# A four-layer convolution network on eight cores: the schedule of layer 1's start and end, and the guard of a division in layer 3

## The edit

Layer 1: the row pair alone becomes the last but one unit (before the unit of rows 56 to 63), and `feeds` and the counts follow. ScalarE makes the copies of pieces 3 and 4 and the high parts of two weights between evictions, not ahead of them. Parts of the last convolution may begin one step later (`FROM`), leaks are issued one step later (`LEAK`). VectorE's last block sums come behind the statistics. `MOVED` is empty, so that `evict_filter` is called for no step. Layer 3: the guard against 0/0 is a bias of the root and an addend of the ratio, VectorE makes the ratio, the buffers are 4 deep (`NS`, `COS`), and the mode sums go to banks 0 and 1.

```diff
-    UNITS = [(TP * p, TP) for p in range(HR // TP)] + [(HR, 1)]
+    UNITS = [(TP * p, TP) for p in range(HR // TP)]
+    UNITS.insert(len(UNITS) - 1, (HR, 1))
...
-    FROM = 3
+    FROM = 4
+    LEAK = 2
+    MOVED = ()
...
-            return (c + 1) // 2
+            return max(p for p in range(NU) if UNITS[p][0] <= TR * c + TR and UNITS[p][0] + UNITS[p][1] > TR * c)
...
             exact(0)
             weight(0, W0, W0P)
-            for n in range(1, NPC):
-                exact(n)
-            weight(1, W3, W3P)
-            weight(2, WF, WFP)
+            exact(1)
+            exact(2)
             act.wait_ge(const_loaded, 16 * len(consts))
             for m in range(ALONE):
                 evict(m)
+                if m < 2:
+                    exact(3 + m)
                 if m == 2:
                     tap0(0)
+                    weight(1, W3, W3P)
+                if m == 3:
+                    weight(2, WF, WFP)
...
-                    if s == ends_at[p] + 1:
+                    if s == min(ends_at[p] + LEAK, len(plan)):
                         leaky(p)
...
-                    dve.wait_ge(conv0_ev, min(2 * p + 3, NT + 1))
+                    dve.wait_ge(conv0_ev, min((r0 + n) // TR, NT) + 1)
...
-            blocks(NT - 1)
             dve.wait_ge(out_ready, 2 * NT)
...
+            blocks(NT - 1)
             scale_shift(TT)
...
-UP = 2.0 ** 30
+UP = 2.0 ** 44
+TINY = 2.0 ** -100
+ROOT_TINY = 2.0 ** -50
...
-    NS = 3
+    NS = 4
+    COS = (2, 3, 6, 7)
...
                 if i >= 2:
-                    gate(pe, cos_read, i - 1, passed)
                     gate(pe, sin_sq, i - 1, passed)
+                if i >= len(COS):
+                    gate(pe, ratio_ready, i - len(COS) + 1, passed)
...
             def root(i):
-                act.wait_ge(guarded, i + 1)
-                nc.scalar.activation(RT[:, i % NS], SC[:, i % NS], ACT.Sqrt).then_inc(root_ready, 1)
-
+                act.wait_ge(square_sums, i + 1)
+                if i >= NS:
+                    act.wait_ge(ratio_ready, i - NS + 1)
+                nc.scalar.activation(RT[:, i % NS], SS[:, i % NS], ACT.Sqrt, bias=tiny[:, 0:1]).then_inc(root_ready, 1)
...
-            def guard(i):
-                dve.wait_ge(square_sums, i + 1)
-
-                v.scalar_tensor_tensor(SC[:, i % NS], SS[:, i % NS], 0.0, SS[:, i % NS], ALU.is_equal, ALU.add).then_inc(guarded, 1)
-                v.scalar_tensor_tensor(group(GY, i), SS[:, i % NS], 0.0, P[:, 2 + i % 2, :], ALU.is_equal, ALU.add
-                                       ).then_inc(cos_read, 1)
-
-            def invert(i):
+            def ratio(i):
                 dve.wait_ge(root_ready, i + 1)
                 v.reciprocal(RT[:, i % NS], RT[:, i % NS]).then_inc(inverse_ready, 1)
+                dve.wait_ge(inverse_ready, i + 1)
+                dve.wait_ge(second_done, i + 1)
+
+                v.scalar_tensor_tensor(group(GY, i), P[:, COS[i % len(COS)], :], ROOT_TINY, RT[:, i % NS], ALU.add, ALU.mult
+                                       ).then_inc(ratio_ready, 1)
...
-                if i == NG - 1:
+                if i == NG - 2:
                     spread(0)
                     spread(1)
-                guard(i)
-                if i >= 1:
-                    invert(i - 1)
-            invert(NG - 1)
+                ratio(i)
...
-            def ratio(i):
-                gate(pool, inverse_ready, i + 1, passed)
-                gate(pool, cos_read, i + 1, passed)
-                nc.gpsimd.tensor_tensor(group(GY, i), group(GY, i), RT[:, i % NS], ALU.mult).then_inc(ratio_ready, 1)
-
```

More of the change, by code:

```diff
@@ L784, in layer1 @@
         filtered = sem("filtered")
+        fil_evicted = sem("fil_evicted")
+        turned = sem("turned")
         convf_done = sem("convf_done")
@@ L800, in adds @@
         def adds(p, n):
-            cleared = (p > 0) + (p == 0 and n >= len(taps(0))) + (p == NU - 1 and n >= len(taps(p)))
-            return depths[p] + min(n, len(taps(p)) - 1) + cleared
+            edges = [q for q in range(p + 1) if UNITS[q][0] in (0, HR) and (q < p or n >= len(taps(p)))]
+            return depths[p] + min(n, len(taps(p)) - 1) + len(edges)
         LATE = [(p, n) for p in range(1, NU) for n in range(1, len(taps(p)) + 1)]
@@ L811, in feeds, with moved, by_dve, by_act @@
         def feeds(c):
-            return (c + 1) // 2
+            return max(p for p in range(NU) if UNITS[p][0] <= TR * c + TR and UNITS[p][0] + UNITS[p][1] > TR * c)
+        def moved(s):
+            p, t = STEPS[s]
+            return UNITS[p][1] == TP and taps(p).index(t) in MOVED
+        def by_dve(s):
+            return sum(not moved(u) for u in range(s + 1))
+        def by_act(s):
+            return sum(moved(u) for u in range(s + 1))
         plan, tile_at = [[] for _ in STEPS] + [[]], {}
@@ L937, in square, with evict_filter @@
                   ).then_inc(tile_squares, 1)
+            def evict_filter(s):
+                p, t = STEPS[s]
+                i = PLAIN.index(s)
+                q, u = STEPS[PLAIN[i - NS]]
+                _, rr, cc = region(*UNITS[p], t)
+                act.wait_ge(fil_done, s + 1)
+                act.wait_ge(added, adds(q, taps(q).index(u)))
+                a(PROD[:, i % NS, rr, cc], rows(2 + 2 * (s % 2), UNITS[p][1])[:, rr, cc], ACT.Identity, bias=b3m[:, t:t + 1]
+                  ).then_inc(fil_evicted, 1)
             deviation(XX)
@@ L963, in _ @@
                         tap0(p + 1)
+                if 0 <= s < len(STEPS) and moved(s):
+                    evict_filter(s)
                 for p in range(NU):
-                    if s == ends_at[p] + 1:
+                    if s == min(ends_at[p] + LEAK, len(plan)):
                         leaky(p)
@@ L1077, in _ @@
                     gate(pe, b3_ready, 1, passed)
-                if s >= 2:
-                    gate(pe, prod_ready, s - 1, passed)
+                if s >= 2 and moved(s - 2):
+                    gate(pe, fil_evicted, by_act(s - 2), passed)
+                elif s >= 2:
+                    gate(pe, prod_ready, by_dve(s - 2), passed)
                 for u in range((n + TR - 1) // TR):
@@ L1102, in _ @@
                 for i, t in enumerate(taps(p)):
-                    gate(pool, prod_ready, first + i + 1, passed)
+                    src, rr, cc = region(r0, n, t)
+                    part = PROD[:, (depths[p] + i - 1) % NS, rr, cc]
+                    if moved(first + i):
+                        gate(pool, fil_evicted, by_act(first + i), passed)
+                        nc.gpsimd.tensor_tensor(part, part, src, ALU.mult).then_inc(turned, 1)
+                        gate(pool, turned, by_act(first + i), passed)
+                    else:
+                        gate(pool, prod_ready, by_dve(first + i), passed)
                     if t == MID:
@@ L1107, in _ @@
                         gate(pool, added, adds(p, i - 1), passed)
-                    _, rr, cc = region(r0, n, t)
-                    nc.gpsimd.tensor_tensor(acc(p)[:, rr, cc], acc(p)[:, rr, cc], PROD[:, (depths[p] + i - 1) % NS, rr, cc], ALU.add
-                                            ).then_inc(added, 1)
+                    nc.gpsimd.tensor_tensor(acc(p)[:, rr, cc], acc(p)[:, rr, cc], part, ALU.add).then_inc(added, 1)
                     if i == 2 and p:
                         filtered_low(p - 1)
-                if p in (0, NU - 1):
+                if r0 in (0, HR):
                     gate(pool, added, adds(p, len(taps(p)) - 1), passed)
-                    edge = slice(0, 64) if p == 0 else slice(64, 128)
+                    edge = slice(0, 64) if r0 == 0 else slice(64, 128)
                     nc.gpsimd.memset(acc(p)[edge, 0, :], 0.0).then_inc(added, 1)
+                    gate(pool, added, adds(p, len(taps(p))), passed)
             filtered_low(NU - 1)
@@ L1294, in _ @@
             for s in range(len(STEPS)):
-                product(s)
+                if not moved(s):
+                    product(s)
                 late_work(s)
@@ L1822, in layer3 @@
         RT = sb("RT", [128, NS, CG * W])
+        tiny = sb("tiny", [128, 1])
         cblk = sb("cblk", [128, 2, CG * W])
@@ L1843, in layer3 @@
         square_sums = sem("square_sums")
-        guarded = sem("guarded")
-        cos_read = sem("cos_read")
+        tiny_ready = sem("tiny_ready")
         root_ready = sem("root_ready")
@@ L1897, in second @@
                 if i >= 2:
-                    gate(pe, cos_read, i - 1, passed)
                     gate(pe, sin_sq, i - 1, passed)
+                if i >= len(COS):
+                    gate(pe, ratio_ready, i - len(COS) + 1, passed)
                 for s in range(2):
                     for c in range(CG):
-                        mm = nc.tensor.matmul(P[:, 2 + 2 * s + i % 2, c * W:c * W + W], T2[:, i % 2, c, s * W:s * W + W],
+                        mm = nc.tensor.matmul(P[:, 4 + i % 2 if s else COS[i % len(COS)], c * W:c * W + W], T2[:, i % 2, c, s * W:s * W + W],
```

(38 more changed lines are left out.)

## The program it belongs to

```python
# layer 1
x0 = conv2d(x, w0, b0)                       # 3x3, 64 -> 64
x1 = conv2d(x0, w1, b1, groups=c)            # depthwise 3x3
out = x1 + x2[:, 0, :, None, None]           # x2: from the channel means of x0
fil = einsum('oc,bchw->bohw', w3, out) + b3  # 64 -> 9 * 64
out = sum(unfold3x3(x0) * fil.reshape(b, c, 9, h, w), axis=2)
out = where(out >= 0, out, 0.2 * out)
out = conv2d(out, wf, bf) + pre              # 3x3, 64 -> 64
# layer 3 (dht2: two multiplications by cas matrices)
cos_part = dht2(x); sin_part = dht2(flip(x))
phase = arctan2(sin_part, cos_part)
y = idht2(low modes of cos_part mixed by weights)
return y * cos(phase)                        # cos(phase) = cos / sqrt(cos^2 + sin^2)
```

## The kernel as it stood

| what | value |
|---|---|
| time, median of 3 runs | 1015.92 us (1011.16 to 1038.81) |
| profiled execution | 1012.66 us; span of its slowest core 1010.9 us |
| busy in the span | PE 815.6 us (81%), DVE 684.8 us (68%), ACT 372.8 us (37%), POOL 383.9 us (38%) |
| layer 1 in the trace | about 312 to 617 us; its steps of taps begin at 369.55 us |
| layer 3 in the trace | about 859 to 1011 us; its two-pass part until 929.68 us |

### One profiled run, no edit

The page is one execution under the profiler, slowest core; times in us unless marked ns, Lnnn a source line. Parts: engine busy times, 40 slices in busy tenths (PEclk is TensorE's granted clock), DMA queues, the critical chain, the costliest instruction groups (busy, mean ns, idle before and its releaser), DMA issues. The chain is left out here.

```text
span 1010.9 us, 12629 instructions; the slowest of 8 cores (1006.9 to 1010.9 us)
## 1 busy us (share of the span) xinstructions
PE 815.6 (81%) x4442; PEld 615.1 (61%) x4442; DVE 684.8 (68%) x1084; ACT 372.8 (37%) x586; POOL 383.9 (38%) x272
## 2 busy tenths in 40 slices
PE   0488898999684689999998774777679995888995
PEld 0377798999643567787776552335224442767982
DVE  2778639569237678889997457112889995599616
ACT  2488835761058654442331121000631111565000
POOL 0000000000000007888887644500488774697205
PEclk9989899999976799999999787999989998899788
DMA  8000000000261000000000004500611111200005
GB/s 185 0 1 1 1 1 1 1 1 1 65 134 64 1 0 1 1 1 1 1 0 1 1 1 72 93 1 1 224 43 42 44 43 41 106 1 2 1 2 166
DMA packets 38751, 33.97 MB, mean 34 GB/s; under 512 B 18753, under 2 KB 36385, under 8 KB 37058
## 3 DMA queue, kind: packets, MB, share of 16 engines
q1 hardware_dynamic: 36914, 32.69, 13.0%
q10 hardware_dynamic: 1776, 0.47, 0.3%
HBM read 24.76 MB, written 4.19 MB: 29 GB/s over the span
## 5 line engine op out<-in xcount | busy, mean ns | idle before, releaser
L1109 POOL TENSOR_TENSOR b_ACC<-b_ACC,b_PROD 128x1016 f32<-128x1016 f32 (+3 forms) x69 | 154.4, 2237 | 428.6 <-DVE b_PROD L1243 422.8
L321 ACT ACTIVATE a_D<-a_LINE,a_COORD 128x512 f32<-128x512 f32 x192 | 119.4, 711 | 48.4 <-PE a_P L389 31.5
L1083 PE MATMUL b_P<-b_G,b_W3P 128*128 128x512 f32 (+1 forms) x300 | 97.1, 406 | 10.5 <-DVE b_PROD L1243 5.3
L543 DVE TENSOR_SCALAR a_D<-a_D 128x1024 f32<-128x1024 f32 x96 | 66.6, 694 | 56.4 <-ACT a_D L321 56.4
L389 PEld LDWEIGHTS a_P<-a_D 128*128 128x128 f32 x768 | 92.3, 197 | 18.6 <-DVE a_D L543 14.9
L389 PE MATMUL a_P<-a_D 128*128 128x128 f32 x768 | 97.0, 284 | 6.5 <-DVE a_D L543 5.2
L406 PE MATMUL a_P<-lines,a_XT 128*128 128x128 f32 x768 | 90.0, 282 | 11.3 <-DVE lines L549 11.3
L406 PEld LDWEIGHTS a_P<-lines,a_XT 128*128 128x128 f32 x768 | 89.6, 198 | 12.4 <-issue 12.4
L1722 DVE TENSOR_TENSOR WP<-d_P,g_G 128x512 f32<-128x512 f32 x144 | 90.7, 684 | 4.3 <-PE d_P L1646 3.5
L1685 POOL TENSOR_TENSOR WP<-WP 128x512 f32<-128x512 f32 x64 | 80.7, 1273 | 20.0 <-DVE WP L1722 19.1
L1243 DVE SCALAR_TENSOR_TENSOR b_PROD<-b_P,b_b3m,lines 128x1016 f32<-128x1016 f32 (+5 forms) x51 | 62.0, 1215 | 35.4 <-PE b_P L1083 35.2
(11 more groups left out here) (319 smaller groups left out, 1397.6 us busy)
## 6 DMA issues: line engine op xcount, KB each, us to landing
WP<-in_w_pairs_dram SPq DMA_DIRECT2D x4, 2080.0 KB, 13.5
a_D<-in_x_dram SPq DMA_DIRECT2D x8, 512.0 KB, 14.1
lines<-in_x_dram SPq DMA_DIRECT2D x8, 512.0 KB, 14.5
lines<-lines SPq DMA_DIRECT2D x128, 32.0 KB, 3.4
out_dram<-lines SPq DMA_DIRECT2D x4, 1024.0 KB, 5.3
WP<-in_blocks_dram SPq DMA_DIRECT2D x12, 288.0 KB, 6.8
a_XT<-in_interp_dram SPq DMA_DIRECT2D x1, 768.0 KB, 6.7
b_ACC<-in_w_dram SPq DMA_DIRECT2D x1, 576.0 KB, 5.1
```

The costliest lines, as they stand in the source:

```text
L321: ins = nc.scalar.activation(D[:, g % UN, m].rearrange("p r w -> p (r w)"), LINE[:, m].rearrange("p r w -> p (r w)"), ACT.Abs, bias=COORD[ ...
L543: v.tensor_scalar(flat(g), flat(g), 1.0, 1.0, ALU.min, ALU.subtract).then_inc(tents_ready, 1)
L1083: mm = nc.tensor.matmul(P[:, 2 + 2 * (s % 2) + u, 0:m * W], W3P[:, w, t, :], (G, GL)[g][:, r0 + TR * u:r0 + TR * u + m, 1:1 + W], start=i ...
L1109: nc.gpsimd.tensor_tensor(acc(p)[:, rr, cc], acc(p)[:, rr, cc], PROD[:, (depths[p] + i - 1) % NS, rr, cc], ALU.add).then_inc(added, 1)
```

## On the chip

Run time went down by 0.66%.

The kernel after took 1007.14 us (median of 8 executions, 1005.82 to 1058.41) against 1015.77 us (1011.16 to 1038.81) for the kernel before on the same chip: a ratio of 0.9934 [0.9919, 0.9949]. That is 9 us above the predicted 998 us and above its range. In some executions one or more cores of a die ran at a lower granted clock and up to 90 us longer; executions that this made over 1% longer are left out of the ratios, and such cores out of the stage times where a row says six cores.

What follows compares the result with a forecast made beforehand. The prediction took each layer's barrier to pass gains on, with VectorE setting layer 3's pace. 8 gained at layer 1's start, 1 lost at its end and 8 gained in layer 3 made 15 us: 1012.66 to 998 us, range 990 to 1005.

Steps and rivals of the forecast that it cites:

- The start of layer 1: Layer 1's head: TensorE's 8.37 us wait for ScalarE's copies all but goes; first step near 361 instead of 369.55, 8 us gained.
- Layer 3: Two-pass stretch: VectorE sets the pace; with less work there it shrinks to TensorE's own time, 8 us gained.
- The end of layer 1: Layer 1's last unit: 1 to 2 us lost, less 0.7 us for moved block sums: 1 us lost.
- the later parts: End of layer 1: `FROM`, letting last-convolution parts begin one step later, takes about 3 us off a stall.
- three tiles of the last convolution: End of layer 1: 18 parts left after the last unit's steps, where before two and a half tiles were left.
- The counter-case of the prediction: End of layer 1: TensorE idle at lower clock for last steps and 18 parts, losing about 15 us; 1013 us or more.
- The block sums: End of layer 1: VectorE's block sums moved behind the statistics, 0.7 us gained.

## Looking back

### Why the prediction missed

The prediction was 998 us (990 to 1005): 8 us gained at the start of layer 1, 1 us lost at its end, 8 us gained in layer 3. The kernel takes 1007.14 us against 1015.77. In mean spans of the cores it gained 7.0 us, not 15. Of the missing 8 us, 1.1 lie at the start of layer 1, 3.5 at its end (4.5 us lost, not 1) and 3.6 in layer 2, for which nothing was forecast. The main cause is the new order of layer 1's units: with it alone put back the mean span was 989.4 us, 12.5 below the kernel after and 19.5 below the one before.

**The start of layer 1: right, 1 us too high.** The forecast was that TensorE's first wait nearly goes and the first step comes 8 us sooner. ScalarE made all input copies before it evicted the first tile, and TensorE stood 8.37 us for it. That wait is now 0.27 us, and the stretch up to the first filter is 6.9 us shorter (55.5 to 48.5). A new wait of TensorE, 2.93 us for a small copy of VectorE's, keeps the rest. With ScalarE's order alone changed in the kernel before, this stretch took 48.9 us.

**Layer 3: right.** 7.5 to 8 us were forecast, on the ground that VectorE set the pace and that with less work on it the stretch shrinks to TensorE's own busy time; 8.2 us came (69.7 to 61.5), and 7.7 us with layer 3's change alone. In 36 us TensorE is now busy 35.94 and VectorE 35.69.

**The end of layer 1: the step that failed, the cost of the new order of the units.** The prediction took 1 to 2 us for order, parts and leaks together, of which the later parts were to save 3, so it gave the order and the later leaks 4 to 5 us. The order costs 10: with the row pair alone put last again and all else as changed, the steps took 241.5 us instead of 251.4. The later parts and leaks did more than was forecast: without them the steps were 4.9 us longer, not 3. On the two cores compared the steps took 252.0 and 241.4 us, and all but 0.3 us of this difference is time in which TensorE waits for products and splits, 23.2 us at the end of the layer with the pair ahead and 12.9 us with it last.

Most of it is a piece that the prediction named and did not add up: the last unit ends on full-size additions of 2.34 + 0.18 us each on GpSimd, a leak and a split. TensorE stands 10.37 us for that split ahead of the last 18 parts, where the other order has 2.34 us: 8.0 us more. The rest was not in the prediction: the lone pair where it now stands. Its steps have an eighth of a full one's work (128x128 against 128x1024) but not an eighth of its latency, nothing full-sized runs between them, and TensorE waits 0.73, 0.89, 0.93 and 3.81 us there, against 0.20 and 2.63 us with the pair last: 3.5 us more. Put last, the same steps fill the time in which the last full unit is added up and split. What the prediction held against the new order besides, that it leaves three tiles of the last convolution to the end instead of two and a half, was misread: in the kernel before, too, 18 parts follow the last wait for a split (at 595.21 us), so nothing of the cost comes from there.

The counter-case of the prediction, TensorE idle at its lower clock for the last steps and all 18 parts, was of this kind but too dark in its price of 15 us: the idle time came, but only the first of the 18 parts were slow. All 18 took 14.6 us, against 14.7 us in the kernel before and 15.2 with the order put back.

**The block sums: forecast as 0.7 us gained, in fact a loss of about 2.** Moved behind the statistics they do end layer 1 sooner, by 1.5 us. But layer 2's network, whose code is unchanged, went from 97.0 to 100.6 us, and with the sums put back alone it was 97.0 again. The prediction let a gain pass through the barrier whole. It did not: the network behind it is a chain of short convolutions and small VectorE operations, and its length depends on how it starts. It took 100.6 us with everything changed, 98.6 us with the order put back and 98.3 us with parts and leaks as before, all with the sums moved, and 96.5 to 97.2 us in every kernel with the sums where they were. So some 1.5 us went with the moved sums whatever the order, and 2 us more came only with the whole change.

These 2 us have a visible place. On 5 of 8 cores GpSimd's first large operation begins 0.2 to 0.3 us ahead of VectorE's, which then takes 2.3 to 2.4 us instead of 0.69, and the convolution behind them starts after a pause of 5.3 to 5.5 us instead of 3.6 to 3.8 and takes 10.8 to 11.0 us instead of 9.7. The network takes 101.8 us on these five cores and 98.5 on the other three. But the meeting alone does not cost that much: with the order put back it happened on seven cores, the convolution took 9.5 us behind the same pause, and the network 98.7 us. With GpSimd's operations held back alone, VectorE's took 0.69 us, the small copy behind it 0.18 us instead of 1.8 to 1.9 (which it takes in the kernel before as well), the matmuls 8.0 us, and the network 95.2 us on all cores: the meeting of the two engines has a price, partly one that the kernel before pays too. The 1.5 us that the other three cores lost against the mean of before lie in single convolutions, whose matmuls ran slower: the first takes 10.1 to 10.5 us instead of 9.6 to 10.1, and a later one 9.7 us instead of 8.0, or 3.8 instead of 2.3. In the kernel before, three cores have such a later one, too, and take 98.0 us, the other five 96.3 to 96.5. Why moving the sums shifts TensorE's clock so is open; no run here isolates it.

Two other explanations of the longer network fell. With layer 3's change alone it took 97.2 us, and with ScalarE's order alone, which brings layer 2 forward by 6 us, 96.5 us.

The terms as measured, in mean us of the cores: -6.9 at the start, +4.5 in the steps (order +10, parts and leaks -4 to -5, block sums -1.5; each is the effect of that part taken back alone, and such effects need not add up), +3.6 in the network, -8.2 in layer 3, and -0.2 elsewhere: -7.2, against a change of the spans of -7.0.

### What to carry to other kernels

When another unit becomes the last of a pipeline, add up what follows its last product, engine by engine; here additions, leak and split left TensorE without work for 10.37 us instead of 2.34. Price a small unit by its latency, not by its work, and put it where it fills the gap of a large one: the place of one row pair was worth 10 us here, more than either intended gain. When a change reorders a tail, count the waits on both sides of the moved piece, not only the chain behind the last one. And when a stage starts a microsecond earlier, measure the unchanged stage behind it too, and look whether two engines now meet there in another order; one wait that fixes the order (here GpSimd behind two small copies) took 3.0 us off the mean span.

### What the runs showed of the hardware

**VectorE and GpSimd hold each other up for whole instructions.** In the network a VectorE operation on 128x512 with two SBUF inputs took 0.69 us when it began 0.05 us ahead of GpSimd's 128x2048 operation, and 2.33 us when it began 0.25 us behind it; a 64x34 copy took 0.18 us alone and 1.76 to 1.92 us against GpSimd. It goes the other way too. Timeline of GpSimd, core 0, first of the kernel with the block sums put back, where VectorE came first, then of the kernel after, where GpSimd did:

```profile
634.97 2.57 POOL L1484 TENSOR_SCALAR g_G<-lines,norm 128x2048 f32<-128x2048 f32 x1 [0.29 <-POOL g_YE L1481]
```

```profile
634.84 2.05 POOL L1484 TENSOR_SCALAR g_G<-lines,norm 128x2048 f32<-128x2048 f32 x1 [0.29 <-POOL g_YE L1481]
636.86 2.48 POOL L1484 TENSOR_SCALAR g_G<-lines,norm 128x2048 f32<-128x2048 f32 x1
```

Where VectorE came first, GpSimd's four operations took 8.66 us, the later three 2.04 us each and the first 0.53 us more: about the 0.64 us that VectorE's operation had left. The Trainium skill ("SBUF — State Buffer", section "SBUF: two separate sides") says that the port pair that both share is an exclusive lock, which whichever starts first has for the whole instruction. The trace agrees: GpSimd's first operation ran until 636.89 us, VectorE's, begun at 635.09 us, ended at 637.42 us, 0.53 us behind it, and GpSimd's second took 2.48 us instead of 2.05. The recorded starts tell who was first only to some 0.1 us: on two cores of the kernel after GpSimd's record begins 0.08 and 0.11 us ahead, and yet VectorE took 0.72 and 0.69 us and GpSimd 2.56 and 2.57.

**The same 18 matmuls of 128x512 took 8.0 to 11.0 us, and the pause before them does not settle which.** Behind pauses of 1.98, 3.76, 5.33 and 5.40 us they took 8.0, 9.7, 9.5 and 11.0 us, at a granted clock of 1.00, 0.82, 0.84 and 0.72 (1.00 is 2.4 GHz, the lower level 1.2 GHz). Later convolutions of the same shape, on one core of the kernel before and each behind a pause of 1.91 us, took 8.0 us at 1.00 and 9.7 us at 0.82. In one pair of kernels 3.4 us more of pause went with 3.0 us of slower matmuls; a delay of the engine between two short convolutions can thus be paid nearly twice, or, as the 5.33 us show, hardly more than once.
